# Expert biases summed by ScalarE and GpSimd instead of TensorE, with four PSUM banks for expert products

**Profiler page.** How to read it: one execution, slowest core, us unless ns; L and a number is a source line. 1 busy time by engine, 2 the same in 40 slices (tenths; PEclk the granted TensorE clock), 3 DMA queues, 4 the chain that set the end, 5 groups by cost and what they waited for, 6 DMA issues and landing times. The chain is left out here.

```text
span 4031.4 us, 57038 instructions
## 1 busy us (share of the span) xinstructions
PE 3536.9 (88%) x18464; PEld 2393.0 (59%) x18464; DVE 3581.8 (89%) x3197; ACT 2977.0 (74%) x5864; POOL 3160.5 (78%) x1469
## 2 busy tenths in 40 slices
PE   7888898988888988988898989888888769999998
PEld 3666666656566666656566666666666555555554
DVE  3999999999999999999999999999999966767666
ACT  5989899989898999898989998988898841111110
POOL 2999999999999999999999999999999950000000
PEclk9999999999999999999999999999999879999999
DMA  4666677666666776666667767666666561211110
GB/s 148 222 226 216 232 240 240 229 227 231 221 219 226 241 238 232 224 236 224 224 222 244 241 228 236 226 217 223 223 220 218 207 225 63 89 63 63 65 66 16
DMA packets 342916, 791.36 MB, mean 196 GB/s; under 512 B 31928, under 2 KB 159424, under 8 KB 337376
## 3 DMA queue, kind: packets, MB, share of 16 engines
q1 hardware_dynamic: 342624, 787.84, 57.8%
HBM read 708.05 MB, written 79.69 MB: 195 GB/s over the span
## 5 line engine op out<-in xcount | busy, mean ns | idle before, releaser
L1228 POOL TENSOR_TENSOR c_sb<-state,c_sb 128x1024 f32<-128x1024 f32 x1024 | 2398.0, 2371 | 66.6 <-DVE state L1121 64.8
L668 PEld LDWEIGHTS y_ps<-ident,c_sb 128*128 128x128 f32 x8192 | 977.8, 146 | 416.4 <-issue 249.2
L668 PE MATMUL y_ps<-ident,c_sb 128*128 128x128 f32 x8192 | 1112.1, 282 | 60.7 <-POOL c_sb L1228 56.7
L941 ACT ACTIVATE decay<-delta,neg_a 128x1024 f32<-128x1024 f32 x912 | 1036.2, 1140 | 160.0 <-DVE state L1121 147.6
L1121 DVE TENSOR_TENSOR_SCAN state<-decay,carry,u_ps 128x1024 f32<-128x1024 f32 x456 | 1058.0, 2339 | 18.9 <-PE u_ps L656 7.9
L1121 DVE TENSOR_TENSOR_SCAN state<-decay,u_ps 128x1024 f32<-128x1024 f32 x456 | 1031.6, 2280 | 20.5 <-PE u_ps L656 9.5
L931 ACT ACTIVATE dxs<-dxT,bT 128x128 f32<-128x128 f32 x2688 | 819.4, 391 | 3.4 <-issue 0.4
L1099 DVE TENSOR_TENSOR u_ps<-dx,u_ps 128x1024 f32<-128x1024 f32 x576 | 697.8, 1211 | 58.9 <-PE u_ps L628 52.4
L656 PE MATMUL u_ps<-ident,dxs 128*128 128x128 f32 x2688 | 395.3, 295 | 208.4 <-DVE state L1121 137.4
L1420 POOL TENSOR_SCALAR rs<-mv 128x4 f32<-128x4 f32 x32 | 7.3, 230 | 695.4 <-DVE mv L1594 695.4
L568 PE MATMUL work<-win,tap_diag 128*128 128x512 f32 x1024 | 493.9, 600 | 36.7 <-ACT delta L885 22.4
(11 more groups left out here) (144 smaller groups left out, 3831.8 us busy)
## 6 DMA issues: line engine op xcount, KB each, us to landing
c_sb<-bc_rows SPq DMA_DIRECT2D x1024, 512.0 KB, 6.0
decay<-bc_rows SPq DMA_DIRECT2D x112, 512.0 KB, 4.0
win<-xi_all SPq DMA_DIRECT2D x23, 1030.0 KB, 8.1
y_half<-ys SPq DMA_DIRECT2D x64, 256.0 KB, 4.5
z_all<-io SPq DMA_DIRECT2D x64, 256.0 KB, 5.5
y_fwd<-y_half SPq DMA_DIRECT2D x64, 256.0 KB, 5.2
y_all<-ys SPq DMA_DIRECT2D x64, 256.0 KB, 4.5
y<-y_all SPq DMA_DIRECT2D x16, 1024.0 KB, 4.9
```

Of the source, the lines that this page charges most:

```text
L668: last = nc.tensor.matmul(y_ps[:, k * P:(k + 1) * P], c_sb[:, r % CRING, k * P:(k + 1) * P], ident[:, :], is_transpose=True, start=(n == 0 ...
L941: nc.scalar.activation(decay[:, s % DECAYS, :], delta[:, g % 2, :], ACT.Exp, scale=neg_a[:, unit_of(u)[2], m, n:n + 1]).then_inc(decay_rea ...
L1228: nc.gpsimd.tensor_tensor(out=c_sb[:, s % CRING, :], in0=state[:, s % RING, :], in1=c_sb[:, s % CRING, :], op=ALU.mult).then_inc(hc_ready, 1)
```

**Timings so far.**

- time, median of 3 runs: 4033.94 us (4033.59 to 4055.47)
- the profiled execution's own time: 4033.18 us
- span of its profile: 4031.4 us
- granted TensorE clock, mean: 0.952
- busy over the span: TensorE, VectorE, ScalarE, GpSimd: 88%, 89%, 74%, 78%
- busy in 3500 to 3600 us: TensorE, VectorE, ScalarE, GpSimd: 93%, 72%, 13%, 6%
- idle of L1491 before VectorE's L1678, whole span: 29.2 us

**Task.**

```python
def _L0_ffn_ref(inputs, gate_w, gate_b, expert_w, expert_b):   # 8 true experts, 2 null, D = 256
    x = inputs.reshape(-1, D)
    gate_probs = jax.nn.softmax(x @ gate_w.T + gate_b, axis=-1)
    weights, selected = jax.lax.top_k(gate_probs, 2)
    ...
    combine_w = jnp.einsum('tk,tke->te', norm_w, one_hot)[:, :NUM_TRUE]
    expert_out = jnp.einsum('td,edh->teh', x, expert_w) + expert_b[None, :, :]
    out = jnp.einsum('te,teh->th', combine_w, expert_out)
```

**Modification.** The bias items leave the list of items (16 a chunk instead of 18), and the banks for items become four instead of three; the router's logits, which had a bank of their own, are written to a bank of the transposes. The bias rows are loaded on all 128 partitions (1 MB by broadcast in place of 8 KB). ScalarE scales each expert's row by cw for each of the four tiles (32 instructions a chunk), GpSimd adds seven of the eight terms to the first in two halves (14 instructions a chunk), and VectorE adds the sum to v, the first half behind tile 2, the second behind tile 3. GpSimd's root for the second norm of chunk c moves to the start of its next body.

```diff
--- before.py
+++ after.py
@@ -1282,17 +1282,15 @@
     EP = NE // 2
 
 
-    ITEMS = TT * EP + TT // 2
-    ADDS = TT * NE + TT // 2
-    BIAS_ITEM = 2 * EP
-    BANKS = 3
+    ITEMS = TT * EP
+    ADDS = TT * NE + 2
+    BANKS = 4
     assert ITEMS % BANKS == 0
     LINKS = 23
 
     def adds_until(m):
 
-        half, rest = divmod(m, ITEMS // 2)
-        return half * (ADDS // 2) + (ADDS // 2 if rest == BIAS_ITEM else 2 * (rest + 1))
+        return 2 * (m + 1) + (1 if m >= 3 * EP else 0)
 
     with ExitStack() as two:
         def sb(name, shape, dt=fp32):
@@ -1306,7 +1304,9 @@
         w_gate = sb("w_gate", [P, KC, NR])
         b_gate = sb("b_gate", [P, NR])
         w_exp = sb("w_exp", [P, KC, NE * DM])
-        b_exp = sb("b_exp", [NE, DM])
+        b_exp = sb("b_exp", [P, NE, DM])
+        term = sb("term", [P, NE, TT, DM])
+        bias = sb("bias", [P, TT, DM])
         first_key = sb("first_key", [P, TT, NR])
         half_power = sb("half_power2", [P, TT])
         y = sb("y", [P, 2, TT, DI])
@@ -1327,11 +1327,9 @@
         hot2 = sb("hot2", [P, TT, NR])
         red = sb("red", [P, 8, TT])
         cw = sb("cw", [P, 2, TT, NR])
-        cwT = sb("cwT", [NE, T])
 
         pO = [pb(f"pO{k}", [P, T]) for k in (0, 1)]
         pT = [pb(f"pT{k}", [P, T]) for k in (0, 1)]
-        pG = pb("pG", [P, T])
         pE = [pb(f"pE{k}", [P, T]) for k in range(BANKS)]
 
         spare2 = sem("spare2")
@@ -1355,8 +1353,8 @@
         lg_ready = sem("lg_ready")
         pr_ready = sem("pr_ready")
         router_step = sem("router_step")
-        cwT_ready = sem("cwT_ready")
-        cwT_taken = sem("cwT_taken")
+        term_ready = sem("term_ready")
+        term_added = sem("term_added")
         item_ready = sem("item_ready")
         added = sem("added")
         result_free = [sem(f"result_free{k}") for k in (0, 1)]
@@ -1394,7 +1392,7 @@
             sp.dma_start(w_out[:, :, :], out_w.rearrange("(k p) e -> p k e", p=P)).then_inc(w_loaded, 16)
             sp.dma_start(w_gate[:, :, :], gate_w.rearrange("(k p) e -> p k e", p=P)).then_inc(w_loaded, 16)
             sp.dma_start(b_gate[:, :], gate_b.partition_broadcast(P)).then_inc(w_loaded, 16)
-            sp.dma_start(b_exp[:, :], expert_b).then_inc(w_loaded, 16)
+            sp.dma_start(b_exp[:, :, :].rearrange("p e d -> p (e d)"), expert_b.rearrange("e d -> (e d)").partition_broadcast(P)).then_inc(w_loaded, 16)
             load(1, 1)
             for e in range(NE):
                 sp.dma_start(w_exp[:, :, e * DM:(e + 1) * DM], expert_w[e].rearrange("(k p) e -> p k e", p=P)).then_inc(e_loaded, 16)
@@ -1421,10 +1419,22 @@
                 pool.wait_ge(rs_mid[k], c + 1)
                 nc.gpsimd.tensor_tensor(out=rs[:, k, :], in0=rs[:, k, :], in1=half_power[:, :], op=ALU.pow).then_inc(rs_ready[k], 1)
 
+            def add_terms(c):
+
+                for e in range(1, NE):
+                    hold(pool, term_ready, NE * c + e + 1, spare2)
+                    if e > 1:
+                        hold(pool, term_added, 2 * (NE - 1) * c + 2 * (e - 1), spare2)
+                    for h in (0, 1):
+                        part = slice(2 * h, 2 * h + 2)
+                        nc.gpsimd.tensor_tensor(out=bias[:, part, :], in0=bias[:, part, :], in1=term[:, e, part, :], op=ALU.add).then_inc(term_added, 1)
+
             def body(c, slot):
+                if not (isinstance(c, int) and c == 0):
+                    root(1, c - 1, EPS)
                 if exists(c, 1):
                     root(0, c + 1, 4 * EPS)
-                root(1, c, EPS)
+                add_terms(c)
 
             nc.gpsimd.memset(ident[:, :], 0.0).then_inc(made, 1)
             nc.gpsimd.memset(half_power[:, :], -0.5)
@@ -1435,6 +1445,7 @@
                                     base=0, pattern=[[-1, P]], channel_multiplier=1).then_inc(made, 1)
             root(0, 0, 4 * EPS)
             run(pool, body)
+            root(1, NCH - 1, EPS)
 
         @block.tensor
         def _(pe):
@@ -1442,6 +1453,8 @@
 
                 pe.wait_ge(in_loaded[slot], loads_of(c, slot))
                 wait(pe, x1T_taken, 2 * c)
+                if not (isinstance(c, int) and c == 0):
+                    pe.wait_ge(router_step, LINKS * (c - 1) + 1)
                 wait(pe, v_ready, 2 * c)
                 for k in range(CT):
                     for t in range(TT):
@@ -1461,7 +1474,6 @@
             def transpose(c, slot):
 
                 pe.wait_ge(norm_ready[0], c + 1)
-                wait(pe, cwT_taken, c)
                 for k in range(KC):
                     for t in range(TT):
                         last = nc.tensor.transpose(pT[k][:, t * P:(t + 1) * P], v[:, slot, t, k * P:(k + 1) * P], ident[:, :])
@@ -1471,7 +1483,7 @@
                 pe.wait_ge(x1T_taken, 2 * c + 2)
                 for t in range(TT):
                     for k in range(KC):
-                        last = nc.tensor.matmul(pG[:, t * NR:(t + 1) * NR], x1T[:, slot, k, t * P:(t + 1) * P], w_gate[:, k, :],
+                        last = nc.tensor.matmul(pT[0][:, t * NR:(t + 1) * NR], x1T[:, slot, k, t * P:(t + 1) * P], w_gate[:, k, :],
                                                 start=(k == 0), stop=(k == KC - 1))
                 last.then_inc(gate_ready, 1)
 
@@ -1485,22 +1497,12 @@
             def pairs(c, slot, t, which=range(EP)):
 
                 for e in which:
-                    m = (t // 2) * (ITEMS // 2) + (t % 2) * EP + e
+                    m = t * EP + e
                     free(c, m)
                     for k in range(KC):
                         last = nc.tensor.matmul(pE[m % BANKS][:, :], x1T[:, slot, k, t * P:(t + 1) * P], w_exp[:, k, e * 2 * DM:(e + 1) * 2 * DM],
                                                 start=(k == 0), stop=(k == KC - 1))
                     last.then_inc(item_ready, 1)
-
-            def biases(c, half):
-
-                m = half * (ITEMS // 2) + BIAS_ITEM
-                pe.wait_ge(cwT_taken, c + 1)
-                free(c, m)
-                for t in (0, 1):
-                    at = (2 * half + t) * P
-                    last = nc.tensor.matmul(pE[m % BANKS][:, t * DM:(t + 1) * DM], cwT[:, at:at + P], b_exp[:, :], start=True, stop=True)
-                last.then_inc(item_ready, 1)
 
             def body(c, slot):
                 more = exists(c, 1)
@@ -1508,15 +1510,9 @@
                 if more:
                     project(c + 1)
                 pairs(c, slot, 0, range(2, EP))
-
-                pe.wait_ge(router_step, LINKS * (c + 1))
-                for t in range(TT):
-                    last = nc.tensor.transpose(pT[0][0:NE, t * P:(t + 1) * P], cw[:, slot, t, 0:NE], ident[:, :])
-                last.then_inc(cwT_ready, 1)
                 pairs(c, slot, 1)
                 if more:
                     transpose(c + 1, 1 - slot)
-                biases(c, 0)
                 pairs(c, slot, 2, range(0, 1))
                 if more:
                     router(c + 1, 1 - slot)
@@ -1524,7 +1520,6 @@
                 if exists(c, 2):
                     turn(c + 2, slot)
                 pairs(c, slot, 3)
-                biases(c, 1)
 
             pe.wait_ge(made, 2)
             turn(0, 0)
@@ -1546,9 +1541,13 @@
                 nc.scalar.activation(pr[:, :, :], lg[:, :, :], ACT.Exp).then_inc(pr_ready, 1)
 
             def body(c, slot):
-                act.wait_ge(cwT_ready, c + 1)
-                wait(act, item_ready, ITEMS * c)
-                nc.scalar.activation(cwT[:, :], pT[0][0:NE, :], ACT.Copy).then_inc(cwT_taken, 1)
+                act.wait_ge(router_step, LINKS * (c + 1))
+                if not (isinstance(c, int) and c == 0):
+                    act.wait_ge(added, ADDS * c)
+                for e in range(NE):
+                    for t in range(TT):
+                        last = nc.scalar.activation(bias[:, t, :] if e == 0 else term[:, e, t, :], b_exp[:, e, :], ACT.Copy, scale=cw[:, slot, t, e:e + 1])
+                    last.then_inc(term_ready, 1)
                 if exists(c, 1):
                     head(c + 1, 1 - slot)
                 if exists(c, 2):
@@ -1563,6 +1562,7 @@
             silu(0, 0)
             head(0, 0)
             silu(1, 1)
+            act.wait_ge(w_loaded, 16 * 4)
             run(act, body)
 
         @block.vector
@@ -1609,7 +1609,7 @@
             def logits(c):
 
                 dve.wait_ge(gate_ready, c + 1)
-                nc.vector.tensor_tensor(out=lg[:, :, :], in0=pG[:, 0:TT * NR].rearrange("p (t e) -> p t e", e=NR),
+                nc.vector.tensor_tensor(out=lg[:, :, :], in0=pT[0][:, 0:TT * NR].rearrange("p (t e) -> p t e", e=NR),
                                         in1=b_gate[:, :].unsqueeze(1).to_broadcast([P, TT, NR]), op=ALU.add).then_inc(router_step, 1)
                 dve.wait_ge(router_step, LINKS * c + 1)
                 nc.vector.tensor_reduce(red[:, 0, :], lg[:, :, :], AX.X, ALU.max).then_inc(router_step, 1)
@@ -1670,7 +1670,7 @@
```

(12 more changed lines are left out.)

**After the run.** New time over old: 0.988, so faster.

| | before | after |
|---|---|---|
| time, median (lowest to highest) | 4038.03 us (4033.59 to 4055.47, 4 runs) | 3990.68 us (3989.67 to 3996.90, 4 runs) |
| the profiled execution's own time, span | 4033.18, 4031.4 us | 3989.67, 3987.9 us |
| from the first router logits (L1612) to the end | 709.2 us | 669.7 us |
| a chunk of phase two, mean of 14 | 44.61 us | 41.65 us |

The ratio of the times is 0.988, with a 95% interval of 0.9855 to 0.9904. The mean chunk is the distance between the second and the last L1612, over 14: (3982.91 - 3358.33)/14 before and (3935.99 - 3352.90)/14 after. Phase one, which the change does not touch, was 4.0 us shorter in the profile after; the other 39.5 us came in phase two: 41.5 us in the 14 chunks and 1.4 us in the first one, less 3.4 us behind the last logits (48.5 us before, 51.9 us after).

What follows compares the result with a forecast made beforehand. TensorE was taken to bound the expert phase; without 2.3, 0.6 and 2.1 us it needs 39.5 us a chunk, but a GpSimd loop makes it 41 us. Over 15 chunks: 4034 - 52 = 3982 us, range 3958 to 4008.

Steps and rivals of the forecast that it cites:

- 3.5 us a chunk over 15 chunks: Expert phase: chunk of 44.5 us falls to 41 us with some friction, 52 us less in all.
- 2.9 us of TensorE's work: Expert phase, each chunk: bias matmuls (L1502) of 2.3 us and weight transposes (L1514) of 0.6 us go.
- 2.1 us of wait: TensorE's wait each chunk for VectorE to free a bank, at its router and gating burst; a fourth bank removes it.
- its floor of 39.5 us for TensorE: Expert phase: TensorE alone needs 44.5 - 2.3 - 0.6 - 2.1 = 39.5 us a chunk.
- A new loop through GpSimd: Expert phase: root, additions, VectorE's work to the next root; 39.2 to 41.5 us, above TensorE's time in every second chunk.
- the bias addition: VectorE's addition of the bias sum within the new loop, priced at 0.7 us.
- the stretches of VectorE: VectorE's in-order work in the loop: 3626.31 to 3642.28 less 2.27 us, then to moments beginning at 3649.00, lasting 1.9 us.
- the 13 additions with their hand-overs: GpSimd's additions before VectorE's first bias addition: 1.2 to 1.3 us each, about 17 us with hand-overs.
- strongest rival: GpSimd's additions take 1.7 us beside busy VectorE, loop about 46 us a chunk, kernel about 4055 us; no separate chance given.
- ScalarE's rows: ScalarE makes 32 scaled rows at 493 ns, 15.8 us a chunk, just fitting before the x1T copies.

Runs made afterwards that it cites:

- Late addition and hold together: The late addition alone, with GpSimd's additions begun only when VectorE has finished L1603 on v; 3979.16 us, ratio 0.985.
- late addition alone: The changed kernel with VectorE adding both halves of the bias sum behind the last tile; 3984.75 us, ratio 0.9854.
- tiny additions: The changed kernel with each GpSimd addition cut to 2 of 256 columns, the rest of the bias sum left out; 3957.45 us, ratio 0.9791.

**Why the prediction held in direction and size, and which steps missed.**

Forecast were 3982 us, within 3958 to 4008; measured were 3990.68 us, 47 us less than before in place of 52.

**That it came so near is in part luck.** The forecast was 3.5 us a chunk over 15 chunks. In the profiles a chunk became 2.96 us shorter, and 0.3 of that is a clock effect for which the forecast had no term (next paragraph). All of phase two became 39.5 us shorter; another 4.0 us came in phase one, which the change does not touch, and the medians lie some 4 us further apart than the two profiles. The end behind the last logits, for which the forecast had no term, became 3.4 us longer; with GpSimd's additions cut to two columns it was 2.8 us shorter than before.

**The gain comes from relieving TensorE, which bounded phase two, and the fourth bank alone gives most of it.** Before, TensorE waited some 2 us a chunk for VectorE's burst of router steps and gating. With a fourth bank alone, all bias work left on TensorE, a chunk fell from 44.61 to 41.88 us and the time to 3999.21 us (ratio 0.9891, 0.9874 to 0.9907). The waits also cost clock: behind three of them the granted clock fell to 1.2 GHz, and the chunks took 46.74, 45.15 and 45.17 us against 44.32 in the others, 0.3 us a chunk in the mean; with the fourth bank it stayed at 2.4 GHz. The whole change gives 41.65 us a chunk (ratio 0.988 at first, 0.9896 in a second set of runs): moving the bias sum off TensorE added no more than 0.2 us a chunk to what the bank gave. The prediction counted both, 2.9 us of TensorE's work and 2.1 us of wait, and its floor of 39.5 us for TensorE was right: with GpSimd's additions cut to two columns each a chunk took 39.10 us. The two gains are not additive, since something else binds before the floor is reached. With the bias sum moved and TensorE still waiting as with three banks a chunk took 42.24 us. So either part alone brings most of the gain, the moved work 2.4 us and the bank 2.7, and both together 2.96; the 0.3 us of clock is in all three.

**A new loop through GpSimd was foreseen, and it binds.** The prediction said that the root of the next chunk, 13 additions, VectorE's bias addition and its work up to the next root form a loop of 39.2 to 41.5 us. The trace shows this loop, with VectorE waiting 1.8 us a chunk for GpSimd at its end; with the bias addition moved behind the last tile that wait went and the chunk fell from 41.65 to 40.45 us.

**The step that missed is the size of the loop.** It measured 43.14 us in place of 41.5, and 40.9 in place of 39.2 in the chunks without VectorE's idle 2.3 us, so it is longer than TensorE's work in every chunk and not, as forecast, in every second one. Term by term: the stretches of VectorE were right (13.68 and 8.66 us against 13.7 and 8.6), the 13 additions with their hand-overs took 17.7 us in place of 17 (1288 ns each, as estimated, with 0.18 us between pairs), and the bias addition took 1.6 us in place of 0.7. That last term is half of the miss. The prediction's strongest rival, additions of 1.7 us beside a busy VectorE and a kernel of 4055 us, did not come: no run shows such a time.

**What stands behind it was left out: VectorE and GpSimd hinder each other.** The prediction considered only that GpSimd might be slowed; it was VectorE. Beside GpSimd's additions its tensor_scalar on v went from 406 to 1039 ns, four a chunk, its bias addition from 687 to 1207 ns on average, and the 40-column subtraction of the router from 200 to 941 ns. The Trainium skill, page SBUF — State Buffer, section Who interferes with whom, says that VectorE and GpSimd share one pair of SBUF ports as an exclusive lock, and that a VectorE instruction contends when it has two SBUF inputs and GpSimd's reads SBUF, or when it runs in a two-port mode. This trace agrees as far as it goes: the slowed additions and router step have two SBUF inputs, while VectorE's scalar_tensor_tensor with one input in PSUM stayed at 483 ns and its reductions at 195 ns. The tensor_scalar has one SBUF tensor as input, and no row tells its mode. By that rule nothing is to be gained from placing the additions elsewhere beside such work. Late addition and hold together were that trial: held back until the tensor_scalar was done, the additions slowed the router's small operations instead, and the chunk took 40.34 us against 40.45 with the late addition alone (an estimated 40.0 without three falls of the clock).

**What is shown and what is not.** That the duration of GpSimd's additions costs 2.55 us a chunk is shown by cutting it. 1.2 of these went when VectorE's addition was moved out of its burst. The other 1.35 are put down to the slowed VectorE operations because there no VectorE instruction waits for GpSimd, and TensorE waits 0.8 us a chunk for the slowed tensor_scalar and 0.5 for banks, against 0.2 in all with the tiny additions. Against it stands that slowing VectorE by 2.2 us a chunk at another place, in place of 3.3, shortened the chunk by only 0.1 us, or an estimated 0.5 without the falls of the clock. No run made the additions without the contention, so this last part is an inference. ScalarE's rows were forecast at 15.8 us a chunk and took 12.9; they bound nothing, since the fastest run has all of them.

**What to carry to other kernels.**

Before moving work off the bounding engine, give the waits around it a spare buffer and measure that alone: here one PSUM bank brought nearly what the bank and the moved work brought together. Work given to an idle engine costs nothing only if no loop of hand-overs through it is longer than the new period that the other engines allow (here 40.9 to 43.1 us against 39.1), so add that loop up, with the place where its result is taken; the result is best taken as late as the order allows. And in such a sum, price every VectorE operation with two SBUF inputs, and every tensor_scalar on SBUF, as it runs beside a busy GpSimd, however small it is.

**What the runs showed of the hardware.**

- Beside GpSimd additions of 1288 ns (512 columns), a VectorE tensor_tensor of 40 columns with both inputs in SBUF took 941 ns in place of 200, and a tensor_scalar of 256 columns 1039 in place of 406. GpSimd itself lost little: two additions took 2.70 us there and 2.50 us elsewhere.
- ScalarE's records overlap: 28 rows of 256 columns, 493 ns each by their mean, took 11.26 us, which is 402 ns each.
- VectorE was idle for 2.3 to 2.6 us with no other engine to wait for five times in every kernel, each time before the moments that open the loop body of two chunks. The loop has six turns, so it branches back five times, and the chunks outside it show no such idle time. This fits the branch as the reason; it was not tried.
- From the second chunk of phase two to 3940 us TensorE's clock fell only within 1 us of the end of waits of TensorE of 1.65 to 2.9 us, to 1.2 GHz for some 3 us (7 us once), and eight matmuls then took 5.1 to 6.6 us in place of 3.7. Not every such wait was followed by a fall: with three banks' waits five of 2.1 us were not. In the three kernels whose waits there stayed under 1.6 us it never fell.
- The same phase one ended up to 16 us apart in different profiles (first logits at 3314.9 to 3331.0 us), while phase two of the same kernel repeated to 0.3 us.
